# A count matrix of a graph attention kernel: blocks of 6 destinations with two tiles of edges instead of 8 with three

## What was changed

Blocks have 6 destinations (212 blocks instead of 160) and two tiles of edges. VectorE's loop is unrolled and builds the one-hots of four blocks with two instructions; ScalarE copies a pair of blocks with one. The weight work is spread over twice as many pairs. Since 6 is no power of two, the place of a destination in its block is found by subtraction and two comparisons instead of by bits, in the main way and in the slow one. Columns of `Ct` behind the last block are set to zero.

```diff
--- before.py
+++ after.py
@@ -30,8 +30,8 @@
 BIG = 1e30
 CODE_DST = 8192
 CODE_TYPE = 2048
-WIN = 8
-RUN = 3
+WIN = 6
+RUN = 2
 
 
 def rgat(nc, x, src, dst, etype, W1, q1, k1, b1, W2, q2, k2, b2, out):
@@ -53,8 +53,9 @@
     HF = F // 2
     EP = 80
     EC = E // EP
-    NW = NP // WIN
+    NW = -(-N // (4 * WIN)) * 4
     SW = NW // 2
+    QUADS = NW // 4
     WM = RS * WIN
     RUNL = RUN * P
     PADL = RUNL
@@ -72,7 +73,7 @@
     PARTS = [(s[0][0], s[-1][1]) for s in SUBS]
     PART = max(d1 - d0 for d0, d1 in PARTS)
     assert STARTS[-1] == N
-    assert EP * EC == E and R == 3 and H == 4 and WM * 2 <= 512 and NW <= 2 * P and HD * 2 == HF
+    assert EP * EC == E and R == 3 and H == 4 and WM * 2 <= 512 and NW <= 2 * P and NW * WIN <= NP and HD * 2 == HF
 
     UNITS = [(b, t) for t0 in (0, DT) for b in range(2) for t in range(t0, t0 + DT)] + [(b, t) for b in range(2, 2 * R) for t in range(NT)]
     NU = len(UNITS)
@@ -164,7 +165,7 @@
         G = take(NW)
         slo_2 = edi.bitcast(BF16).rearrange("p (n a) -> p n a", a=2)
         mcode_2 = u0.bitcast(BF16).rearrange("p (n a) -> p n a", a=2)
-        NOH = 4 * RUN
+        NOH = 8 * RUN
         oh_s = take(NOH * P // 2).bitcast(BF16).rearrange("p (n s) -> p n s", n=NOH)
         ohs = [oh_s[:, i, :] for i in range(NOH)]
         ohm_s = take(NOH * WM // 2).bitcast(BF16).rearrange("p (n m) -> p n m", n=NOH)
@@ -323,7 +324,7 @@
         RING = NX
         PAIRS = NW // 2
         PRE = 8
-        WT_AT = {5 * (i - PRE) // 2: i for i in range(PRE, R * KT)}
+        WT_AT = {5 * (i - PRE): i for i in range(PRE, R * KT)}
         WQ_AT = {p + 2: i for p, i in WT_AT.items()}
         WQ_AT.update({i: PRE - 2 + i for i in range(2)})
         T_AT = max(WT_AT) + 4
@@ -666,10 +667,9 @@
             act.sem_inc(S["c_ready"], 2)
             for pair in range(PAIRS):
                 act.wait_ge(S["c_done"], pair + 3)
-                for c in range(2):
-                    d = (2 * pair + c) * WIN
-                    last = nc.scalar.activation(Ct[:, :, d:d + WIN], ps[pair % 2][:, c * WM:(c + 1) * WM].rearrange("p (a b) -> p a b", b=WIN), copy)
-                last.then_inc(S["c_ready"], 1)
+                d = 2 * pair * WIN
+                nc.scalar.activation(Ct[:, :, d:d + 2 * WIN].rearrange("p a (c b) -> p a c b", c=2),
+                                     ps[pair % 2][:, 0:2 * WM].rearrange("p (c a b) -> p a c b", c=2, b=WIN), copy).then_inc(S["c_ready"], 1)
                 if pair - 1 in WT_AT:
                     wt_out(WT_AT[pair - 1])
                 if pair - 1 in WQ_AT:
@@ -1006,11 +1006,11 @@
 
             for pair in range(PAIRS):
                 h = pair % 2
-                pe.wait_ge(S["oh"], pair + 1)
+                pe.wait_ge(S["oh"], pair // 2 + 1)
                 pe.wait_ge(S["c_ready"], pair + 1)
                 for c in range(2):
                     for t in range(RUN):
-                        n = (h * 2 + c) * RUN + t
+                        n = (pair % 4 * 2 + c) * RUN + t
                         last = mm(ps[h][:, c * WM:(c + 1) * WM], ohs[n], ohm[n], start=t == 0, stop=t == RUN - 1)
                 last.then_inc(S["c_done"], 1)
                 if pair in WT_AT:
@@ -1189,24 +1189,29 @@
             link(V.tensor_scalar(small[0:SW, 10:12], small[0:SW, 10:12], float(E - 1), None, ALU.min))
             V.tensor_copy(smalli[0:SW, 2:4], small[0:SW, 10:12]).then_inc(S["off_ready"], 1)
 
-            def unpack(codes, window, column, source, t0, t1):
+            def unpack(codes, column, source, t0, t1):
 
                 link(V.tensor_scalar(t0, codes, P - 1, None, ALU.bitwise_and))
                 link(V.tensor_copy(source, t0))
                 link(V.tensor_scalar(t0, codes, 7, 63, ALU.logical_shift_right, ALU.bitwise_and))
                 link(V.tensor_scalar(t1, codes, 11, 3, ALU.logical_shift_right, ALU.bitwise_and))
                 link(V.scalar_tensor_tensor(column, t1, float(NT - 16), t0, ALU.mult, ALU.add))
-                link(V.tensor_scalar(t0, codes, 13, WIN - 1, ALU.logical_shift_right, ALU.bitwise_and))
-                link(V.scalar_tensor_tensor(column, column, float(WIN), t0, ALU.mult, ALU.add))
-                link(V.tensor_scalar(t0, codes, 16, None, ALU.logical_shift_right))
-                link(V.tensor_copy(window, t0))
+                V.tensor_scalar(column, column, float(WIN), None, ALU.mult).then_inc(S["chain"], 1)
+                V.tensor_scalar(t0, codes, 13, None, ALU.logical_shift_right).then_inc(S["chain"], 1)
+                links[0] += 2
+                dve.wait_ge(S["chain"], links[0])
 
             dve.wait_ge(S["run_tr"], 1)
             link(V.tensor_copy(edi, ps[2][:, 0:NE]))
             dve.sem_inc(S["edi_ready"], 1)
-            unpack(edi, f0, f1, slo, u0, u1)
-            link(V.tensor_tensor(f0, f0, wid, ALU.is_equal))
-            link(V.scalar_tensor_tensor(mcode, f1, 1.0, f0, ALU.add, ALU.mult))
+            unpack(edi, f1, slo, u0, u1)
+            link(V.scalar_tensor_tensor(wid, wid, -float(WIN), u0, ALU.mult, ALU.add))
+            V.scalar_tensor_tensor(mcode, f1, 1.0, wid, ALU.add, ALU.add).then_inc(S["chain"], 1)
+            V.tensor_scalar(f0, wid, 0.0, None, ALU.is_ge).then_inc(S["chain"], 1)
+            links[0] += 2
+            dve.wait_ge(S["chain"], links[0])
+            link(V.scalar_tensor_tensor(f0, wid, float(WIN), f0, ALU.is_lt, ALU.mult))
+            link(V.tensor_tensor(mcode, mcode, f0, ALU.mult))
             link(V.tensor_scalar(mcode, mcode, -1.0, None, ALU.add))
 
             for o, v in ((slo_2, slo), (mcode_2, mcode)):
@@ -1217,17 +1222,14 @@
             dve.wait_ge(S["flag_tot"], 1)
             V.tensor_copy(smalli[0:1, 4:5], ps[1][0:1, 0:1]).then_inc(S["flag_ready"], 1)
 
-            with dve.Fori(0, 2) as s:
-                with dve.Fori(0, SW // 4) as j:
-                    for h in range(2):
-                        dve.wait_ge(S["c_done"], s * (SW // 2) + j * 2 + (h + 1))
-
-                        col = s * (RUN * SW) + j * (4 * RUN) + h * (2 * RUN)
-                        for o, w, iota, codes in ((oh_s, P, i_s, slo_2), (ohm_s, WM, i_m, mcode_2)):
-                            last = V.tensor_tensor(o[:, h * 2 * RUN:(h + 1) * 2 * RUN, :].rearrange("p n (b a) -> p n b a", a=2),
-                                                   iota[:, :].rearrange("p (b a) -> p b a", a=2).unsqueeze(1).broadcast_to([P, 2 * RUN, w // 2, 2]),
-                                                   codes[:, bass.ds(col, 2 * RUN), :].unsqueeze(2).broadcast_to([P, 2 * RUN, w // 2, 2]), ALU.is_equal)
-                        last.then_inc(S["oh"], 1)
+            for quad in range(QUADS):
+                h, col = quad % 2, quad * 4 * RUN
+                dve.wait_ge(S["c_done"], max(1, 2 * quad))
+                for o, w, iota, codes in ((oh_s, P, i_s, slo_2), (ohm_s, WM, i_m, mcode_2)):
+                    last = V.tensor_tensor(o[:, h * 4 * RUN:(h + 1) * 4 * RUN, :].rearrange("p n (b a) -> p n b a", a=2),
+                                           iota[:, :].rearrange("p (b a) -> p b a", a=2).unsqueeze(1).broadcast_to([P, 4 * RUN, w // 2, 2]),
+                                           codes[:, col:col + 4 * RUN, :].unsqueeze(2).broadcast_to([P, 4 * RUN, w // 2, 2]), ALU.is_equal)
+                last.then_inc(S["oh"], 1)
             dve.wait_ge(S["c_ready"], NW // 2 + 2)
             dve.wait_ge(S["flag_ready"], 1)
             held = dve.value_load(smalli[0:1, 4:5], min_val=0, max_val=E)
@@ -1235,16 +1237,23 @@
                 before = links[0]
                 nat, nat0, nat1 = (v.bitcast(I32)[0:EP, 0:EC] for v in (edi_, u0_, u1_))
                 link(V.tensor_copy(nat, code[0:EP, :]))
-                unpack(nat, f0_[0:EP, 0:EC], f1_[0:EP, 0:EC], slo_[0:EP, 0:EC], nat0, nat1)
+                unpack(nat, f1_[0:EP, 0:EC], slo_[0:EP, 0:EC], nat0, nat1)
+                link(V.tensor_copy(f0_[0:EP, 0:EC], nat0))
+                fits = u1_[0:EP, 0:EC]
                 dve.sem_inc(S["fb_used"], 1)
                 with dve.Fori(0, NW) as w:
 
                     dve.sem_inc(S["fb_free"], 1)
-                    V.tensor_scalar(wid_[0:EP, 0:EC], f0_[0:EP, 0:EC], float(WIN * CODE_DST), wrow[0:EP, bass.ds(w, 1)], ALU.mult, ALU.is_equal).then_inc(S["fb_c"], 1)
-                    dve.wait_ge(S["fb_c"], w * 2 + 1)
-                    V.scalar_tensor_tensor(mcode_[0:EP, 0:EC], f1_[0:EP, 0:EC], 1.0, wid_[0:EP, 0:EC], ALU.add, ALU.mult).then_inc(S["fb_c"], 1)
+                    V.tensor_scalar(wid_[0:EP, 0:EC], f0_[0:EP, 0:EC], float(CODE_DST), wrow[0:EP, bass.ds(w, 1)], ALU.mult, ALU.subtract).then_inc(S["fb_c"], 1)
+                    dve.wait_ge(S["fb_c"], w * 5 + 1)
+                    V.scalar_tensor_tensor(mcode_[0:EP, 0:EC], wid_[0:EP, 0:EC], 1.0 / CODE_DST, f1_[0:EP, 0:EC], ALU.mult, ALU.add).then_inc(S["fb_c"], 1)
+                    V.tensor_scalar(fits, wid_[0:EP, 0:EC], 0.0, None, ALU.is_ge).then_inc(S["fb_c"], 1)
```

(8 more changed lines are left out.)

## The program it belongs to

```python
def rgat_conv(x, W, q, k, b, src, dst, etype, heads, out_ch, n_nodes):
    xr = jnp.einsum('nd,rdf->rnf', x, W)
    oi = xr[etype, dst]
    oj = xr[etype, src]
    alpha = jax.nn.leaky_relu(oi @ q + oj @ k, NEG_SLOPE)
    m = jax.ops.segment_max(alpha, dst, num_segments=n_nodes)
    e = jnp.exp(alpha - m[dst])
    z = jax.ops.segment_sum(e, dst, num_segments=n_nodes)
    a = e / (z[dst] + EPS)
    msg = (a[:, :, None] * oj.reshape(-1, heads, out_ch)).reshape(-1, heads * out_ch)
    return jax.ops.segment_sum(msg, dst, num_segments=n_nodes) + b

h = jax.nn.elu(rgat_conv(x, W1, q1, k1, b1, src, dst, edge_type, 4, 192, n))
out = rgat_conv(h, W2, q2, k2, b2, src, dst, edge_type, 1, 768, n)
return _layernorm(x + out, axis=-1)
```

## Baseline

| | |
|---|---|
| median of three runs | 1328.75 us (1328.39 to 1333.36) |
| span of the profiled execution | 1329.1 us |
| TensorE matmuls busy | 1274.4 us (96%) |
| TensorE weight loads busy | 1143.9 us (86%) |
| VectorE busy | 1018.1 us (77%) |
| ScalarE busy | 761.0 us (57%) |
| DMA, mean over the span | 147 GB/s |

### One profiled run, no edit

One profiled execution on the slowest core, in us unless ns is written; L12 is line 12 of the kernel. 1 busy time (PEld: TensorE's weight loads), 2 busy tenths in 40 slices (PEclk: granted clock), 3 DMA queues, 4 the chain that ended last, 5 costly groups with the idle time before them and its releaser, 6 DMA issues.

```text
span 1329.1 us, 19263 instructions
## 1 busy us (share of the span) xinstructions
PE 1274.4 (96%) x7144; PEld 1143.9 (86%) x7144; DVE 1018.1 (77%) x1334; ACT 761.0 (57%) x1264; POOL 6.5 (0%) x21
## 2 busy tenths in 40 slices
PE   5889999999999999999999999999989999999996
PEld 4666665666669999999999999999989999999995
DVE  1778989999949989989989976868935455756554
ACT  2454543222159979979979964228634443564462
POOL 1000000000000000000000000000000000000000
PEclk9899999999999999999999999999999999999998
DMA  9222013111173333333333225864377675789870
GB/s 317 86 78 84 30 43 125 48 48 48 36 208 112 100 100 100 101 99 96 99 99 96 60 72 179 279 235 153 142 275 275 233 249 195 255 268 310 288 234 33
DMA packets 93783, 195.66 MB, mean 147 GB/s; under 512 B 15997, under 2 KB 66238, under 8 KB 93698
## 3 DMA queue, kind: packets, MB, share of 16 engines
q1 hardware_dynamic: 93408, 193.77, 44.3%
q0 software_dynamic: 192, 0.57, 0.1%
q10 hardware_dynamic: 98, 0.16, 0.0%
HBM read 154.62 MB, written 39.85 MB: 146 GB/s over the span
## 4 chain that ended last, share of the span: by engine, by line
PE 75%; DVE 14%; ACT 4%; DMA 3%; issue 3%; PEld 1%; SPq 0%; DVEq 0%; POOL 0%; ACTq 0%
PE ps L1148 23%; PE ps L1106 23%; PE ps L937 13%; PE ps L962 10%; PE ps L1014 3%; DVE arena L1274 3%; DVE arena L1331 2%; DVE arena L1335 1%; PE ps L910 1%; DMA arena<-in_L_gnn_W 1%; ACT arena L700 1%; DMA arena<-code_d,smalli 1%; ACT arena L701 1%; DVE ps L1403 1%; DVE misc L1284 1%
## 5 line engine op out<-in xcount | busy, mean ns | idle before, releaser
L1106 PE MATMUL ps<-arena 128*128 128x193 f32 x2400 | 396.7, 327 | 1.8 <-DVE arena L1335 1.5
L1106 PEld LDWEIGHTS ps<-arena 128*128 128x128 f32 x2400 | 392.1, 190 | 4.2 <-DVE arena L1335 3.6
L937 PE MATMUL ps<-arena,xT 128*128 128x384 f32 (+1 forms) x720 | 246.0, 490 | 0.9 <-issue 0.9
L700 ACT ACTIVATE arena<-arena,misc 128x640 f32<-128x640 f32 x240 | 196.9, 821 | 31.3 <-DVE arena L1331 23.4
L937 PEld LDWEIGHTS ps<-arena,xT 128*128 128x128 f32 x720 | 131.6, 190 | 79.6 <-issue 3.2
L701 ACT ACTIVATE arena<-arena,misc 128x640 f32<-128x640 f32 x240 | 195.7, 816 | 0.0
L1331 DVE TENSOR_TENSOR arena<-arena 128x1280 f32<-128x1280 f32 x120 | 178.3, 1486 | 21.1 <-ACT arena L701 20.8
L1335 DVE SCALAR_TENSOR_TENSOR arena<-arena,Ct 128x1280 f32<-128x1280 f32 x120 | 179.2, 1493 | 14.0 <-DVE arena L1331 9.6
L1274 DVE SCALAR_TENSOR_TENSOR arena<-arena,misc 128x1250 f32<-128x1250 bf16 x108 | 155.6, 1507 | 2.2 <-ACT arena L650 2.2
L817 ACT ACTIVATE g_hi<-arena 128x512 fp32r<-128x512 f32 (+2 forms) x90 | 49.7, 552 | 158.5 <-PE ps L1148 143.2
L1148 PE MATMUL ps<-x2a,g_hi 128*128 128x384 f32 (+1 forms) x600 | 131.7, 342 | 5.1 <-issue 5.1
(11 more groups left out here) (167 smaller groups left out, 1387.9 us busy)
## 6 DMA issues: line engine op xcount, KB each, us to landing
x2a<-xr_d SPq DMA_DIRECT2D x45, 776.0 KB, 4.4
x2b<-xr_d SPq DMA_DIRECT2D x45, 776.0 KB, 4.5
arena<-xr_d SPq DMA_DIRECT2D x120, 193.0 KB, 2.4
xr_d<-stg SPq DMA_DIRECT2D x60, 384.0 KB, 3.2
arena<-ab_d SPq DMA_DIRECT2D x12, 1280.0 KB, 6.3
xr_d<-bb SPq DMA_DIRECT2D x60, 193.0 KB, 2.3
arena<-in_L_gnn_W SPq DMA_DIRECT2D x5, 2304.0 KB, 9.4
arena<-in_L_gnn_W SPq DMA_DIRECT2D x7, 1152.0 KB, 6.9
```

The lines of the kernel that those rows point to most:

```text
L700: nc.scalar.activation(weights1(g, r, t)[:, h, :], abr[:, r, h, :], ACT.Exp, bias=qk1t[:, t, col + R * H:col + R * H + 1])
L937: last = mm(unit1_bank(u)[:, 0:w], xT[:, kt, t * P:(t + 1) * P], v, start=kt == 0, stop=kt == KT - 1)
L1106: last = mm(bank1(g, i)[:, o:o + HD + 1], weights1(g, r, t)[:, h, i * P:(i + 1) * P], xring[t % NX][:, o:o + HD + 1], start=False, stop=Tr ...
```

## A guess before measuring

TensorE and a nearly full VectorE were taken to bound the count matrix from 101 us, handshakes adding waits before. Likeliest 11 us less there and 2 us less before make 13, so about 1315 us, 8 times in 10 between 1304 and 1324.

## Measured

About level: a run takes 0.18% less time than it did.

The changed kernel takes 1329.16 us (median of 20 runs, 1328.04 to 1330.72), the one before 1330.96 us in the same series. The ratio is 0.9982, with a 95% interval of 0.9975 to 0.9988: about 2 us faster where 1315 us, some 14 less, was forecast. The profiled execution spans 1328.0 us against 1329.1 before.

The account below looks back on a forecast made before the run.

Parts of the forecast that it names:

- VectorE stops being a limit: Count loop: about 0.69 us per 1024 one-hot elements; a quad at most 1.59 us, 53 take 84 us against 116.
- The second part takes 59 to 65 us: Count matrix from 101 us: 60 transform steps (41.4 us) plus 57 pairs at 0.30 to 0.41 us; 9 to 15 less.
- The edge gather and unpacking before 46 us stay within 1 us: Ahead of the count matrix: gathering and unpacking edges would change by no more than 1 us.
- The first part (up to the first transform step) takes 49 to 58 us: Count matrix before 101 us: 46 to 52 us of work over 50 pairs plus 3 to 6 waiting; 2 us less.
- The gain arrives undiminished at the end: Behind the count matrix: VectorE's masked maxima move earlier as a whole, so the 13 us reach the kernel's end.
- The strongest way to a slower kernel: First part: 50 pairs keep 2.0 us each, 102 us instead of 55; kernel 1365 us. Slower by over 0.5%: chance 0.04.

Follow-up runs that it names:

- the run with both edits: The changed kernel with gathers of 112 rows instead of 106 and weight work at every 2.5 pairs instead of every 5; 1311.91 us, ratio 0.9856 to the kernel before.

## Review

### Why the prediction was wrong

The main cause of the measured outcome: the change shortens the second part of the count matrix (from the first transform step on) by 12 us, and 11 us of it are lost earlier, 6.6 by a late start behind a gather of edge codes with 106 rows, and 4.3 in the first part, where the weight work was spread over twice as many pairs. With six unused rows added to each gather (112) and the weight work at every 2.5 pairs as before, the otherwise unchanged new kernel took 1311.91 us, against 1329.16 for the change and 1331 for the kernel before.

- *VectorE stops being a limit.* Right. Its busy time from 101 to 175 us fell from 68.75 to 46.65 us, and it waits for TensorE.
- *The second part takes 59 to 65 us where 73 to 74 stood.* Right, 61.0. Four matmuls of 180 columns take 0.31 us, six of 240 took 0.61: the pitch follows the columns (0.077 and 0.102 us each), which was the better end of the range. The weight loads of 0.098 us did not bound it. About 1.7 of the 61.0 us come from TensorE's clock, which stood at half for the first 3.4 us of this part; the forecast had no term for it.
- *"The edge gather and unpacking before 46 us stay within 1 us."* This step failed, and it is the larger miss by a little; the forecast gave no reason for it. The blocks became 212 in two halves of 106, so each gather has 106 rows instead of 80. The first gather landed 15.46 us after its issue instead of 7.49, and GpSimd's issue of one took 1.56 us instead of 0.91. Only 112 rows in place of 106, six of them unused, brought 6.42 us (8.11 in a second kernel) and a kernel 8 us faster; 110 rows brought 8.32 us. The kernel before, made to gather 106 rows, showed 15.94 us and lost 10 us. It is not the number of rows or bytes, but what divides the number: 80 and 112 are multiples of 16, 110 is 10 x 11, 106 is 2 x 53. The sizes of the packets show the division itself: the rows went in 16 shares with 80 and with 112 rows, in 11 with 110, and in two shares of 53 with 106.
- *The first part (up to the first transform step) takes 49 to 58 us, with 3 to 6 us of waiting.* It took 58.4. The work was 44.35 us, a little under the 46 to 52 forecast; the mis-sized term was the waiting, 14.05 us. Before the change it was 8.4 us, and the forecast gave no reason why it should be less with 50 pairs in this part instead of 27. Waiting grew with the pairs, about 0.3 us for each, before as after. With the weight work at every 2.5 pairs again, and 27 pairs in this part, TensorE's idle time fell to 8.3 us, as before the change, and the kernel took 1321.5 us; 5.8 of the 7.7 us won are idle time, and about 1.7 the clock, which stayed full at the start of the second part there. Putting the weight product two pairs later mostly moved the waits to other instructions (11.3 us over 52 pairs, 0.22 each, and 1326.9 us). So the 0.3 us is a fit to three kernels, and which engine makes a pair wait stays open.
- *The gain arrives undiminished at the end.* Right, as far as a gain was there: in the run with both edits the maxima started 16.0 us earlier than in the changed kernel and the kernel ended 17.3 us earlier.
- *The strongest way to a slower kernel, a round trip per pair of 2.0 us over 50 pairs.* It did not come: waiting grew with the pairs, but the 50 pairs and the weight work took 58.4 us, not 102.

The Trainium skill, DMA: Bandwidth & Descriptors, section "Why a DMA increments its semaphore by 16 and not by 1", says in its paragraph on how many engines a DMA uses that the generator looks at each access pattern's slowest dimension that is not of size 1 and "picks the largest k ≤ 16 that divides both of those dim sizes". By that 80 and 112 rows go to 16 engines, 110 to 11 and 106 to 2. The trace agrees in the number of shares that the packet sizes show, 16, 16, 11 and 2; it does not name the engine of a packet.

### What to carry to other kernels

When a tile count changes, look at every transfer whose row count follows it, even if it moves less data: 106 rows cost 8 us of a kernel, and 6 unused rows more gave them back. Work that is interleaved into a loop to fill gaps should be spread by what the loop leaves idle; spreading it over more and shorter iterations made TensorE wait through more of them. And when a large change moves little, lay the stage boundaries of the two chains side by side: here the gain was whole, and the losses stood ahead of it.

### What the runs showed of the hardware that was not expected

- Not every gather of 106 rows was slow. In the changed kernel the first (2000 bytes a row, beside loads that kept the DMA engines full) landed in 15.46 us and the second (1024 bytes a row, with the engines 30% busy) in 6.03. With 112 rows the second landed in 6.59 us, beside full engines. Size and load differ at once, so this is no clean comparison; that the few shares cost time only beside other loads is not shown.
- The profile shows the difference in packets too. Between 13 and 31 us the changed kernel moved 593 packets under 512 bytes, the one with 112 rows 121, and the one before 113:

```profile
DMA packets 2477, 5.89 MB, mean 327 GB/s; under 512 B 593, under 2 KB 668, under 8 KB 2476
```

```profile
DMA packets 2204, 6.45 MB, mean 358 GB/s; under 512 B 121, under 2 KB 251, under 8 KB 2203
```

  (the changed kernel first, then the one with 112 rows). Of the 593, 536 belong to the first two gathers and have 4 to 12 bytes: for each gather 14 shares with four bytes in place of a row, and 16 packets of 4 bytes. What the chip uses them for is not shown.
- Where the weight work was spread over 50 pairs, TensorE's granted clock was at half at the start of the second part: in the changed kernel (0.50 from 112.6 to 116.0 us) and, with 112 rows, at the same place (0.50 from 103.6 to 107.0). With the weight work at every 2.5 pairs and nothing else altered it stayed full there, in the changed kernel (1.00 from 98.9 to 103.0) as with 112 rows (1.00 from 88 to 96). So it comes with the spreading, in one profiled execution of each; what in it lowers the clock is not shown.
